# Target rows broadcast from ScalarE's queue, and the next step's comparisons ahead of the residual

### What is the reference?

```python
f = layernorm(x)
z = leaky_relu((f @ W_s.T)[src] + (f @ W_t.T)[dst], 0.2)
e = z @ W_attn
alpha = softmax of e over the edges with the same src
agg[d] = sum over the edges with dst == d of alpha * f[src]
x = x + agg @ W_fc.T + b_fc
x = x + moe(layernorm(x))      # router, softmax, top 2 of 6, three dense layers per expert
```

### What does the change do?

In the score pass the broadcast of a span's target rows moves from SyncE's queue to ScalarE's, where it is issued after the exponentials and indices of the half step and ahead of the weighting, one span further ahead than before. In the alpha pass the one-hot of the next step's low numbers and its two unweighted one-hots are computed ahead of the residual; before, the two one-hots came behind the residual, and the low numbers at the start of the next step.

```diff
@@ -556,19 +556,11 @@
                             sp.dma_start(kept_rows[bass.ds((PARTS * g + part) * P, P), k * D:(k + 2) * D],
                                          ps_rows[q % ring // 2][:, :, FW:FW + D]).then_inc(kept_stored[q % ring // 2], 16)
 
-                    def load_row(b, h):
-
-                        if not isinstance(b, int) or b > 1:
-                            hold(sp, one_hot_ok, PARTS * (b - 1))
-                        sp.dma_start(dst_row[h][:, :], local_flat[bass.ds(b * SPAN, SPAN)].partition_broadcast(P)).then_inc(rows_in[h], 16)
-
                     def step(g, first):
                         for h in range(2):
                             if h == 1 and not first:
                                 keep_rows(g - 1, range(ring // 2, TILES))
                             b = 2 * g + h
-                            if not isinstance(b, int) or b < spans - 1:
-                                load_row(b + 1, 1 - h)
                             at = [sp.value_load(begin_i[0:1, bass.ds(PARTS * b + j, 1)], min_val=0, max_val=nodes - P) for j in range(PARTS)]
                             if not first:
 
@@ -583,7 +575,6 @@
                                 if j // PTS_BY == h:
                                     load_features(PT_EARLY + PTS * g + j, j, g)
                         keep_rows(g, range(ring // 2))
-                    load_row(0, 0)
                     for m in range(PT_EARLY):
                         load_features(m, m % PTS, m // PTS)
                     step(0, True)
@@ -694,6 +685,12 @@
 
                         act.activation(idx[h][:, :], span_cols(idx_ps, b), ACT.Copy).then_inc(idx_ok, 1)
 
+                    def load_row(b, h):
+
+                        if not isinstance(b, int) or b > 1:
+                            act.wait_ge(one_hot_ok, PARTS * (b - 1))
+                        act.dma_start(dst_row[h][:, :], local_flat[bass.ds(b * SPAN, SPAN)].partition_broadcast(P)).then_inc(rows_in[h], 16)
+
                     def exps(b, h):
                         act.wait_ge(less_ok, b + 1)
                         act.activation(weight[h][:, :], weight[h][:, :], ACT.Exp).then_inc(exp_ok, 1)
@@ -720,12 +717,16 @@
                                 exps(2 * g + h - 1, 1 - h)
                                 if not isinstance(g, int) or 2 * g + h + 1 < spans:
                                     next_idx(2 * g + h + 1, 1 - h)
+                            if not isinstance(g, int) or 2 * g + h + 2 < spans:
+                                load_row(2 * g + h + 2, h)
+                            if not (first and h == 0):
                                 weigh_rows(2 * g + h - 1, 1 - h)
                             for j in pts(g):
                                 if j // PTS_BY == h:
                                     keep_features(PT_EARLY + PTS * g + j, j, PT_EARLY // PTS + g)
-                    next_idx(0, 0)
-                    next_idx(1, 1)
+                    for h in range(2):
+                        load_row(h, h)
+                        next_idx(h, h)
                     for m in range(PT_EARLY):
                         keep_features(m, m % PTS, m // PTS)
                     step(0, True)
@@ -1683,7 +1684,6 @@
                         def step(g, more=True):
                             route = not isinstance(g, int) or g > 1
                             if more:
-                                stretch_lo(dve, g, 0)
                                 stretch_alpha(dve, g, 0)
                             if route:
                                 normal(dve, g - 2)
@@ -1700,17 +1700,19 @@
                                 route_top(dve, g - 2)
                                 route_probs(dve, g - 2)
                                 route_shares(dve, g - 2)
+                            if more and (not isinstance(g, int) or g < steps - 1):
+                                stretch_lo(dve, g + 1, 0)
+                                stretch_raw(dve, g + 1, 0)
+                                stretch_raw(dve, g + 1, 1)
                             if (not isinstance(g, int) or g > 0) and (more or g == steps):
                                 residual(dve, g - 1)
-                            if more and (not isinstance(g, int) or g < steps - 1):
-                                stretch_raw(dve, g + 1, 0)
-                                stretch_raw(dve, g + 1, 1)
                             if route:
                                 places(dve, g - 2)
                         dve.tensor_tensor(moved[:, 1:stretches], base[:, 0:stretches - 1], base[:, 1:stretches], ALU.subtract).then_inc(lo_ok, 1)
                         dve.wait_ge(lo_ok, 2)
                         dve.tensor_scalar(moved[:, 1:stretches], moved[:, 1:stretches], node_id[:, 0:1], None, ALU.add).then_inc(lo_ok, 1)
                         dve.wait_ge(lo_ok, 3)
+                        stretch_lo(dve, 0, 0)
                         for q in range(PARTS):
                             stretch_raw(dve, 0, q)
                         for g in range(3):
```

### Where does the old version spend its time?

One profiled execution on the slowest core, in us unless ns is written; L12 is line 12 of the kernel. 1 busy time (PEld: TensorE's weight loads), 2 busy tenths in 40 slices (PEclk: granted clock), 3 DMA queues, 4 the chain that ended last, 5 costly groups with the idle time before them and its releaser, 6 DMA issues. The chain is left out here.

```text
span 4631.6 us, 84193 instructions
## 1 busy us (share of the span) xinstructions
PE 3969.2 (86%) x21759; PEld 3455.0 (75%) x21759; DVE 2730.3 (59%) x8724; ACT 1546.1 (33%) x5185; POOL 2721.6 (59%) x2717
## 2 busy tenths in 40 slices
PE   5888888889898898888884788888888888599999
PEld 4767777777777777777773677777777777599999
DVE  5335555555656565556563466666666666477777
ACT  2422222122212121212121344544444445244444
POOL 0036667666766676667772666666766675244444
PEclk9989999999999999999997889998999999699999
DMA  5767877777777877787776788878888876222221
GB/s 172 231 209 230 253 241 219 230 251 245 227 231 243 253 218 224 242 247 219 230 228 107 238 234 215 216 214 230 214 213 219 231 227 179 49 70 69 69 70 57
DMA packets 581844, 922.14 MB, mean 199 GB/s; under 512 B 115683, under 2 KB 431946, under 8 KB 581516
## 3 DMA queue, kind: packets, MB, share of 16 engines
q0 software_dynamic: 156864, 461.03, 36.7%
q1 hardware_dynamic: 292510, 315.00, 21.9%
q10 hardware_dynamic: 132398, 145.28, 9.4%
HBM read 706.83 MB, written 216.03 MB: 199 GB/s over the span
## 5 line engine op out<-in xcount | busy, mean ns | idle before, releaser
L614 POOL DMA_INDIRECT ps_rows<-node_table,sc_idx x1584 | 1502.9, 949 | 964.0 <-issue 396.0
L668 PE MATMUL pt_rows<-ps_rows,ident 128*128 128x258 f32 x3168 | 1009.9, 401 | 247.3 <-DMA ps_rows<-node_table,sc_idx 244.6
L745 DVE SCALAR_TENSOR_TENSOR sc_unused<-pt_rows,w_sign 128x258 f32<-128x258 f32 x1584 | 652.3, 424 | 942.0 <-PE pt_rows L668 939.3
L1340 POOL DMA_INDIRECT f_rows<-node_table,mx_idx x792 | 835.7, 1055 | 479.0 <-ACT mx_idx L1433 249.2
L664 PE MATMUL pt_rows<-pt_block,one_hot 128*128 128x258 f32 x3168 | 988.3, 394 | 0.3 <-DVE sc_unused L745 0.3
L668 PEld LDWEIGHTS pt_rows<-ps_rows,ident 128*128 128x128 f32 x3168 | 588.4, 194 | 446.6 <-DMA ps_rows<-node_table,sc_idx 369.1
L1421 PE MATMUL agg_bank<-f_rows,alpha_hot 128*128 128x256 f32 x3168 | 736.3, 385 | 34.3 <-ACT alpha_hot L1410 34.1
L1421 PEld LDWEIGHTS agg_bank<-f_rows,alpha_hot 128*128 128x128 f32 x3168 | 594.9, 192 | 133.7 <-ACT alpha_hot L1410 47.5
L1410 ACT ACTIVATE alpha_hot<-alpha_hot,alpha 128x128 f32<-128x128 f32 x1584 | 482.9, 389 | 460.0 <-DVE alpha L1390 460.0
L664 PEld LDWEIGHTS pt_rows<-pt_block,one_hot 128*128 128x128 f32 x3168 | 579.5, 196 | 68.1 <-DVE sc_unused L745 0.9
L629 PEld LDWEIGHTS node_sums<-hi_hot,lo_hot 128*128 128x128 f32 x3168 | 438.6, 193 | 34.0 <-issue 4.7
(11 more groups left out here) (245 smaller groups left out, 4936.6 us busy)
## 6 DMA issues: line engine op xcount, KB each, us to landing
kept_rows<-ps_rows SPq DMA_DIRECT2D x396, 256.0 KB
f_rows<-kept_rows ACTq DMA_DIRECT2D x66, 1536.0 KB, 13.3
sc_dst_row<-local_flat SPq DMA_DIRECT2D x66, 768.0 KB, 6.4
ps_rows<-node_table,sc_idx POOLq DMA_INDIRECT x1584, 4.0
lo_row<-lo_flat SPq DMA_DIRECT2D x33, 768.0 KB, 7.4
node_table<-proj ACTq DMA_DIRECT2D x98, 258.0 KB, 2.6
tokens<-tok SPq DMA_DIRECT2D x32, 768.0 KB
pt_block<-pt_table SPq DMA_DIRECT2D x132, 129.0 KB, 3.4
```

Of the source, the lines that this page charges most:

```text
L614: gp.indirect_dma_start(ps_rows[r // 2][:, q % 2, 0:(h + 1) * FW], None, pair_rows if h else node_table, bass.IndirectOffsetOnAxis(ap=idx[ ...
L668: pe.matmul(pt_rows[r][:, 0:FW], ident[:, :], ps_rows[q % ring // 2][:, q % 2, 0:FW], start=False, stop=True).then_inc(z_ok, 1)
L745: dve.scalar_tensor_tensor(unused[r][:, :], pt_rows[r][:, 0:FW], 0.0, w_sign[:, :], ALU.max, ALU.mult, accum_out=e_all[:, bass.ds(n, 1)]). ...
L1340: gp.indirect_dma_start(f_rows[q][:, k, :], None, node_table, bass.IndirectOffsetOnAxis(ap=idx[q][:, k:k + 1], axis=0)).then_inc(gathered[ ...
```

### How fast was the old version?

| what | value |
|---|---|
| time, median of 3 runs | 4634.3 us (4626.44 to 4640.33) |
| profiled execution: its time, its span | 4633.37 us, 4631.6 us |
| 300 to 2500 us (score pass): busy PE, DVE, ACT, POOL | 1945.79, 1257.84, 484.12, 1490.82 us |
| the same: DMA share, GB/s | 0.76, 232 |
| 2600 to 3950 us (alpha pass): busy PE, DVE, ACT, POOL | 1134.31, 855.82, 644.78, 886.63 us |
| the same: granted clock, DMA share, GB/s | 0.91, 0.79, 216 |
| `sc_dst_row<-local_flat`, SyncE's queue, x66, 768 KB each | 6.4 us from issue to landing |
| `lo_row<-lo_flat`, SyncE's queue, x33, 768 KB each | 7.4 us from issue to landing |

### Faster or slower?

The edit hardly moved the run time (-0.46%).

The changed kernel takes 4609.88 us (median of 5 runs, 4589.82 to 4624.37), the kernel before 4629.91 us (median of 5 runs); the ratio is 0.9954, 95% interval 0.9931 to 0.9976. The gain is small because two large effects oppose each other.

A forecast was written before the change was run, and what follows sets the result against it. The prediction took TensorE as busy for 1946 of 2200 us in the score pass, with nearly all the rest waiting for gathered rows. It summed 4634 - 65 - 10 to about 4559 us and predicted 4560 us, 4480 to 4650.

The forecast's parts named there:

- The broadcast stands ahead of the stores on SyncE's queue, and gathers wait for those stores: Score pass: a step's first gather waits for a store issued about 10 us before, behind a 768 KB broadcast and target blocks.
- Only part of the stall goes, 2 us per step, 65 us in all: Score pass: the broadcast on ScalarE's queue still competes with stores and gathers; 2 us gained per step, about 65 us.
- The comparison can't begin before its row lands, the next alpha comes 3 us later, and the sums start at about the same time: Alpha pass: row lands at 3222.1 us, next alpha comes at 3232.5 instead of 3229.4, sums start about unchanged at 3234.6.
- VectorE's removed wait for the look-up pays for its new wait for the row, 0.3 us gained per step: Alpha pass: VectorE's old wait for the look-up offsets its new one for the row; 0.3 us per step, 10 us in all.
- The strongest way to the other side: alpha 3 us late lengthens the alpha pass by 96 us: Alpha 3 us later in 32 steps adds 96 us, gather contention eats half of 65: about 4700 us; chance of slower 0.19.

### Why was the prediction wrong?

The prediction was 4560 us, 65 us gained in the score pass and 10 in the alpha pass; measured were 4609.88 us, against 4629.91 us before. That the miss is only 50 us is partly luck: the score pass gained 28 us more than its term. **The main cause is in the alpha pass: it became 71 us longer, and took back most of the 93 us that the score pass gained.** VectorE now comes to the low-number comparison 6.2 us before its row has landed, so the step's first alphas come late, TensorE waits about 8 us in front of the sums, and the sums then start at the lower clock: 8.0 us instead of 5.4 in the median step, 75 us more in 32 steps.

- *The broadcast stands ahead of the stores on SyncE's queue, and gathers wait for those stores.* Right. With the broadcast on ScalarE's queue alone the kernel took 4532.34 us against 4638.11 us (ratio 0.9776), and with it left on SyncE's queue but behind the stores 4484.43 us (0.9678). The Trainium skill, "DMA: Bandwidth & Descriptors", section "Queues, rings and completion order", says that SyncE and ScalarE each own a queue row, that each DMA engine consumes one row's descriptors in order, and that it takes turns between rows packet by packet. The runs agree as far as they go: the order on one queue (ratio 0.9678) and the choice of queue (0.9776) both moved the time.
- *Only part of the stall goes, 2 us per step, 65 us in all.* Too small. It was 93 us between the two traces, 2.8 us per step. GpSimd's wait for stores fell by 86 us, TensorE's wait for gathers by 52 us; the estimate left out TensorE's own busy time, which fell by 38 us for the same matmuls. That these 38 us are matmuls behind stalls at a lower clock fits one stall (granted clock 0.77 from 1556 to 1561 us, behind it) and is not shown for the rest.
- *The comparison can't begin before its row lands, the next alpha comes 3 us later, and the sums start at about the same time.* Right, nearly to the number. In the step shown, counted from the end of the routing shares, alpha was forecast at 16.4 us and came at 16.7 (before: 13.3); the sums were forecast at 18.5 us and came at 18.9 (before: 18.4).
- *VectorE's removed wait for the look-up pays for its new wait for the row, 0.3 us gained per step.* **This step failed.** It put the gain of the alpha pass at 10 us; the alpha pass lost 71 us. It treated waits as equal wherever they stand. In length they did balance: wait and look-up ahead of the first sums took 382 us of TensorE before and 383 us now, in 32 steps. Before, in a typical step, TensorE's 5.4 us wait stood in front of the look-up, which then ran at a granted clock of 0.52 and took 5.2 us, while ScalarE prepared the weights; the sums behind it ran at 1.00 and took 5.4 us. Now the look-up takes 2.9 us, to no use, and the sums start at 0.50. With the row loaded earlier, and VectorE's order as changed, the alpha pass fell from 1432.7 to 1346.7 us and the kernel took 4525.63 us against 4638.11 us, so the late row is where the loss starts. With the look-up computed three times, to keep TensorE at work during the wait, the alpha pass was 1390.7 us though the row was as late as ever (kernel 4561.91 us against 4600.83 us before on that chip); its steps had a median of 41.8 us where the first sums took 5.4 us and of 43.4 us where they took 6.9 to 8.4 us, so the cost comes through the slow sums.
- *The strongest way to the other side: alpha 3 us late lengthens the alpha pass by 96 us.* That is nearly what happened there, 71 us, by another mechanism than was named: not the late alpha itself, as the sums began only 0.5 us later in the step, but the clock after the wait.

The Trainium skill, "TensorE: Matmul & The Clock Gate", section "HAM oscillation — how this bites in real kernels", says that a long enough wait between short groups of matmuls lets the clock drop, so that every next group starts slow. This trace agrees: 0.50 at the start of the sums, after 8.0 us without work.

What stays open, first, is why the broadcast on ScalarE's queue gains 52 us less than behind the stores on SyncE's. That it is in flight beside the stores is one possible reason, argued from the timeline alone; that SyncE waits less for VectorE with the other order (2.9 us against 40.3 us) is another. Open is also how much of the alpha pass's gain with the threefold look-up, 42 us by the traces and some 20 us by the ratios, belongs to the chip it ran on. And with the low-number comparison alone put back in its old place the kernel took 4557.60 us, its alpha pass still 33 us longer than in the old order; the two one-hots that stayed forward cost that much, by a way that was not tested.

### What carries over to other kernels?

When a change moves a wait instead of removing it, look at what the engine does right behind the wait: here a slow stretch of TensorE was cheap on work that something else covered, and dear on the work that the rest of the step waited for. Before an instruction is moved forward in an in-order engine, compare the landing of its data with the time at which the engine will reach it, and move the load as well: here 86 us hung on issuing one load earlier. A large transfer that nobody waits for soon belongs behind the small stores on its queue that free buffers; that order alone was worth 3.2%.

### What did the runs show of the hardware?

After a wait of 5.3 us the granted clock of TensorE in the next 5 us was 0.52, after one of 8.0 us it was 0.50 in the next 3.9 us and 0.86 in the 4 us behind them. After waits of about 2.5 us the same 24 matmuls took 5.44 us in some steps and 7.13 us in others of the kernel with the threefold look-up, so a shorter wait did not settle which of the two it would be.
